# Attention scores by bands of 32 rows per head: exponentials of 1024 columns, maxima from single banks

**Trace summary.** How to read it: one execution, slowest core, us unless ns; L and a number is a source line. 1 busy time by engine, 2 the same in 40 slices (tenths; PEclk the granted TensorE clock), 3 DMA queues, 4 the chain that set the end, 5 groups by cost and what they waited for, 6 DMA issues and landing times.

```text
span 592.9 us, 12821 instructions
## 1 busy us (share of the span) xinstructions
PE 551.4 (93%) x5043; PEld 318.6 (54%) x5043; DVE 444.1 (75%) x811; ACT 397.4 (67%) x774; POOL 196.8 (33%) x193
## 2 busy tenths in 40 slices
PE   6798899998999989999999998899999999999994
PEld 4433333333333333333333344469889898898974
DVE  3889879996798967989897258746767868677541
ACT  2587789987888878898888830044665646655651
POOL 3058030024420063400158010240735626346234
PEclk9999999999999999999999999999999999999998
DMA  8600000000000000000000004122735556356133
GB/s 280 241 2 1 1 1 3 2 1 38 2 36 2 2 37 1 37 2 1 37 38 2 36 19 140 34 60 72 163 112 117 144 136 148 108 107 163 16 36 35
DMA packets 23807, 35.80 MB, mean 60 GB/s; under 512 B 3459, under 2 KB 16196, under 8 KB 23620
## 3 DMA queue, kind: packets, MB, share of 16 engines
q1 hardware_dynamic: 17604, 26.59, 13.8%
q0 software_dynamic: 6144, 8.39, 8.3%
HBM read 26.59 MB, written 8.39 MB: 59 GB/s over the span
## 4 chain that ended last, share of the span: by engine, by line
PE 67%; DVE 18%; ACT 5%; issue 4%; POOL 3%; DMA 1%; POOLq 0%; ACTq 0%; DVEq 0%; SPq 0%
PE ps L1719 15%; PE ps L1726 15%; PE ps L1488 12%; DVE mquart L1016 11%; PE ps L1475 6%; PE ps L1454 6%; PE ps L1384 2%; ACT probs L741 2%; PE ps L1345 2%; POOL xn L528 2%; PE ps L1360 1%; PE ps L1697 1%; PE ps L1672 1%; ACT osb L641 1%; PE ps L1513 1%
## 5 line engine op out<-in xcount | busy, mean ns | idle before, releaser
L1016 DVE TENSOR_REDUCE mquart<-ps 128x2 f32<-128x802 f32 x256 | 241.9, 988 | 33.4 <-PE ps L1454 30.2
L741 ACT ACTIVATE probs<-ps 128x512 f32<-128x512 f32 (+1 forms) x416 | 222.9, 599 | 24.0 <-PE ps L1475 20.8
L1488 PE MATMUL ps<-probs,vp 128*32 128x256 f32 (+1 forms) x1664 | 132.7, 391 | 4.5 <-ACT osb L641 4.5
L1454 PE MATMUL ps<-kpad,qrows 64*128 64x401 bf16 x512 | 90.6, 337 | 3.7 <-DVE mquart L1016 3.1
L1475 PE MATMUL ps<-qfull,kpad 64*128 64x256 bf16 (+1 forms) x832 | 89.8, 272 | 2.8 <-ACT x L762 0.9
L1313 DVE TENSOR_TENSOR h1l<-hf,h1h 128x512 fp32r<-128x512 f32 x64 | 44.4, 693 | 56.0 <-ACT hf L868 56.0
L867 ACT ACTIVATE h1h<-ps,b1T 128x512 fp32r<-128x512 f32 x64 | 44.0, 687 | 53.8 <-PE ps L1719 53.6
L1726 PE MATMUL ps<-w2h,h1h 128*128 128x256 f32 x256 | 73.8, 288 | 2.2 <-DVE h1l L1313 1.5
L1726 PE MATMUL ps<-w2l,h1h 128*128 128x256 f32 x256 | 72.4, 283 | 0.0
L1726 PE MATMUL ps<-w2h,h1l 128*128 128x256 f32 x256 | 72.3, 283 | 0.0
L1475 PEld LDWEIGHTS ps<-qfull,kpad 64*128 64x128 bf16 (+1 forms) x832 | 38.9, 96 | 48.2 <-ACT probs L741 25.1
(11 more groups left out here) (198 smaller groups left out, 682.3 us busy)
## 6 DMA issues: line engine op xcount, KB each, us to landing
w1raw<-in_L_ffn_w SPq DMA_DIRECT2D x16, 512.0 KB, 4.6
w2raw<-in_L_ffn_w SPq DMA_DIRECT2D x16, 512.0 KB, 4.7
xs<-in_x SPq DMA_DIRECT2D x4, 512.0 KB, 7.7
ctx_sb<-in_ctx SPq DMA_DIRECT2D x3, 512.0 KB, 5.8
out<-xs SPq DMA_DIRECT2D x3, 512.0 KB, 2.6
x_rows<-x SPq DMA_DIRECT2D x3, 512.0 KB, 2.6
b2b<-in_L_ffn_b SPq DMA_DIRECT2D x1, 1024.0 KB, 11.1
out<-xs SPq DMA_DIRECT2D x2, 256.0 KB, 2.0
```

What stands on the lines that cost most here:

```text
L741: nc.scalar.activation(out_p, ps[0:w, next_bank(), :], ACT.Exp, scale=float(SCALE)).then_inc(s_ex, 1)
L1016: nc.vector.tensor_reduce(mquart[:, u % 2, t, a, :, kq], ps[:, b:b + 2, 0:MAXW], AX.X, ALU.max).then_inc(s_mr, 1)
L1454: last = mm(ps[:, bank + b, 0:MAXW], qrows[band(b), g, q:q + P], kpad[band(b), g, a, lo:lo + MAXW], start=True, stop=True)
L1488: last = mm(ps[32 * hh:32 * hh + 32, PV, 0:UW], vp[0:w, kt, g, hh, :], probs[0:w, step % PROBS, hh, :], start=(kt == 0), stop=(kt == NKT - 1))
```

**Old kernel.**

| | us |
|---|---|
| median of 3 runs | 595.37 (594.85 to 595.54) |
| the profiled execution's own time | 594.75 |
| its span in the profile | 592.9 |
| busy in the span: TensorE, VectorE, ScalarE, GpSimd | 551.4, 444.1, 397.4, 196.8 |
| VectorE reductions of the max tiles, x256 | 241.9 |
| ScalarE exponentials, x416 | 222.9 |

**Reference program.**

```python
q, k, v = heads(layernorm(x) @ Wq + bq), heads(ctx @ Wk + bk), heads(ctx @ Wv + bv)   # 8 heads of 4
attn = softmax(q @ k.T / sqrt(32))                                  # 8 x 2048 x 1601
x = x + tanh(g_xattn) * (merge(attn @ v) @ Wo + bo)
scores = softmax(layernorm(x) @ router_w + router_b)                # 2048 x 8
G, idx = top_k(scores.T, 512)                                       # 512 tokens for each of 8 experts
h1 = relu(toks[idx] @ w1 + b1); eo = h1 @ w2 + b2                   # 256 -> 1024 -> 256
x = x + tanh(g_ffn) * scatter_add(eo * G)
```

**Modification.** Each score matmul contracts over the 32 rows of one head alone. `kbands` holds the keys unpadded; `kturned` is a copy with the two halves of 64 partitions exchanged, and `qturned` a copy of the lower 64 rows of the queries in the upper 64, all three made by DMA where a copy is needed. Scores use rows 0 to 63 and maxima rows 64 to 127. A max tile is one head: one matmul, one bank, one reduction of 401 columns; there are 32 of them for each unit, in three rotating banks, spread three key tiles ahead. The scores of a key tile fill two adjacent banks, and one exponential of 1024 columns reads both; two such pairs rotate. The split of the queries of chunks 1 to 3 moves from ScalarE to GpSimd as a whole, the padding operations on VectorE and ScalarE go, the first stage's copies of weights are merged into fewer instructions, and some side work is tied to other key tiles. The first loop over the max tiles does its side work after every second tile.

```diff
-TILES = UQ * 2 * QUARTERS
-LEAD = 4
+TILES = UQ * 2 * QUARTERS * 2
+LEAD = 3
...
-        kpad = ar("kpad", [P, NG, 2, KEYS], BF16)
+        kbands = ar("kbands", [P, NG, KEYS], BF16)
+        kturned = ar("kturned", [P, NG, KEYS], BF16)
...
-        qfull = ar("qfull", [P, NG, CW], BF16)
+        qturned = ar("qturned", [P, NG, 2, CW], BF16)
+        qfull = ar("qfull", [P, NG, 2, CW], BF16)
...
-        krows = ar("krows", [P, 2, CW], BF16)
...
 
-            return n % 3
+            return 2 * (n % 2)
 
         def dve_bank(n):
 
-            return 3 + 2 * (n % 2)
-
-        def band(p):
-
-            return slice(64 * p, 64 * p + 64)
...
+            return 4 + n % 3
+
+        def score_band(p):
+
+            return slice(32 * p, 32 * p + 32)
+
+        def max_band(b):
+
+            return slice(64 + 32 * b, 64 + 32 * b + 32)
+
+        def half_tile(j):
+
+            a, j = divmod(j, TILES // 2)
+            return 1 - a, j // (2 * QUARTERS), j // 2 % QUARTERS, j % 2
+
+        def place_of(head):
+
+            return 2 * (head % 2) + head // 2
+
+        PLACE = 11
...
+        O_THIS, O_LAST, BACK_AT, WO_AT = (2, 4), (0, 4), (0, 7), (0, 12)
         XN_AT, Q_AT = ((0, 9), (0, 11)), ((1, 3), (1, 6))
-        X2_AT, ROUTER_AT = ((2, 6), (2, 8)), ((2, 10), (2, 12))
+        X2_AT, ROUTER_AT = ((2, 6), (2, 7)), ((2, 9), (2, 12))
...
-        LN1_AT, LN2_AT = ((0, 0), (0, 1), (0, 2), (0, 3)), ((1, 2), (1, 3), (1, 4), (1, 5))
+        LN1_AT = {(u, NKT - CT + t): (c, t) for c, u in ((2, 1), (3, PER_CHUNK + 1)) for t in range(CT)}
+        LN2_AT = ((1, 4), (1, 5), (1, 6), (1, 7))
...
 
+            def turn_keys(j, g):
+
+                lo, w = KB[j]
+                sp.wait_ge(s_rows, BLOCKS.index(("k", j, g)) + 1)
+                sp.dma_start(kturned[64:P, g, lo:lo + w], kbands[0:64, g, lo:lo + w]).then_inc(s_kup[g], 16)
+                sp.dma_start(kturned[0:64, g, lo:lo + w], kbands[64:P, g, lo:lo + w]).then_inc(s_kdown[g], 16)
+
+            def turn_queries(c, g):
+
+                sp.wait_ge(s_rows, rows_of(c, g))
+                if c > 1:
+                    sp.wait_ge(s_mm, TILES * (PER_CHUNK * (c - 2) + PARTS * (g + 1)))
+                sp.dma_start(qturned[64:P, g, c % 2, :], qrows[0:64, g, CW * c:CW * c + CW]).then_inc(s_qt[NG * (c % 2) + g], 16)
+
...
+            def split_queries(c, g, n):
+
+                pool.wait_ge(s_t1, n)
+                pool.wait_ge(s_xf, n + 1)
+                nc.gpsimd.tensor_scalar(c1[:, :], xf[:, g, :], cst[:, C_MASK:C_MASK + 1], None, ALU.mult).then_inc(s_c1, 1)
+                split_rest(pool, nc.gpsimd, n, g, CW)
+                pool.wait_ge(s_t1, n + 1)
+                nc.gpsimd.tensor_scalar(c2[:, :], t1[:, :], cst[:, C_MASK + 1:C_MASK + 2], None, ALU.mult).then_inc(s_c2, 1)
+                split_rows(pool, nc.gpsimd, n, CW, qrows[:, g, CW * c:CW * c + CW])
 
...
                 mask = C_MASK + 2 * (kind == "k")
-                nc.scalar.activation(c1[:, 0:w], ps[:, bank, 0:w], ACT.Identity, bias=biasneg[:, col:col + 1],
-                                     scale=cst[:, mask:mask + 1]).then_inc(s_c1, 1)
+                if n < len(BLOCKS):
+                    nc.scalar.activation(c1[:, 0:w], ps[:, bank, 0:w], ACT.Identity, bias=biasneg[:, col:col + 1],
...
-            def pad_k1(j):
-
...
-            def exp(u, kt, p):
+            def exp(u, kt):
 
                 w = kt_rows(kt)
                 step = NKT * u + kt
-                act.wait_ge(s_sc, 2 * step + p + 1)
-                if p == 0:
-                    at_least(act, s_pv, step + 1 - PROBS)
-                out_p = probs[0:w, step % PROBS, 2 * p:2 * p + 2, :].rearrange("p h q -> p (h q)")
-                nc.scalar.activation(out_p, ps[0:w, next_bank(), :], ACT.Exp, scale=float(SCALE)).then_inc(s_ex, 1)
+                act.wait_ge(s_sc, step + 1)
+                at_least(act, s_pv, step + 1 - PROBS)
+                bank = next_bank()
+                nc.scalar.activation(probs[0:w, step % PROBS, :, :].rearrange("p h q -> p (h q)"),
+                                     ps[0:w, bank:bank + 2, :].rearrange("p b q -> p (b q)"), ACT.Exp, scale=float(SCALE)).then_inc(s_ex, 1)
...
+                at_least(act, s_sc, NKT * (u + 1 - PER_CHUNK))
+                take(qfull[0:64, g, :, UW * h:UW * h + UW], ps[0:64, next_bank(), :].rearrange("p (v q) -> p v q", v=2), s_qf)
...
-                    if c + 1 < NC and (r, kt - 2) in Q_AT:
-                        split_middle(NKB + NG * (c + 1) + Q_AT.index((r, kt - 2)), "q", CW)
...
-                for b in range(2):
-                    last = nc.vector.tensor_scalar(kpad[:, 0, b, lo:lo + w], krows[:, j % 2, 0:w],
-                                                   cst[:, C_HEAD + b:C_HEAD + b + 1], None, ALU.mult)
-                last.then_inc(s_kpad0, 1)
+                split(j, j % 2, w, 2, kbands[:, 0, lo:lo + w])
...
             def max_tile(n):
 
                 u, j = divmod(n, TILES)
-                t, a, kq = j // (2 * QUARTERS), j // QUARTERS % 2, j % QUARTERS
+                a, t, kq, b = half_tile(j)
                 dve.wait_ge(s_mm, n + 1)
-                b = next_bank()
-                nc.vector.tensor_reduce(mquart[:, u % 2, t, a, :, kq], ps[:, b:b + 2, 0:MAXW], AX.X, ALU.max).then_inc(s_mr, 1)
+                nc.vector.tensor_reduce(mquart[:, u % 2, t, a, b, kq:kq + 1], ps[:, next_bank(), 0:MAXW], AX.X, ALU.max).then_inc(s_mr, 1)
...
-                if n >= 3:
-                    pe.wait_ge(*act_readers[n - 3])
+                if n >= 2:
+                    pe.wait_ge(*act_readers[n - 2])
...
-                if n >= 2:
-                    pe.wait_ge(*dve_readers[n - 2])
+                if n >= 3:
+                    pe.wait_ge(*dve_readers[n - 3])
...
-                t, a, kq = j // (2 * QUARTERS), j // QUARTERS % 2, j % QUARTERS
+                a, t, kq, b = half_tile(j)
...
-                if n < 4:
-                    pe.wait_ge(s_kpad0, n + 1)
+                if n == 0:
                     pe.wait_ge(s_xf, 4)
-                if (c, g, h, j) == (0, 1, 0, 0):
-                    pe.wait_ge(s_kpad1, 4)
...
+                if h == 0 and j == TILES // 2:
+                    if c == 0:
+                        pe.wait_ge(s_kup[g], 64)
+                    pe.wait_ge(s_qt[NG * (c % 2) + g], 16 * (c // 2 + 1))
                 bank = next_dve((s_mr, n + 1))
-                lo, q = MAXSTEP * kq, CW * c + UW * h + P * t
-                for b in range(2):
-                    last = mm(ps[:, bank + b, 0:MAXW], qrows[band(b), g, q:q + P], kpad[band(b), g, a, lo:lo + MAXW], start=True, stop=True)
-                last.then_inc(s_mm, 1)
+                lo, q = MAXSTEP * kq, UW * h + P * t
+                rows = max_band(b)
+                queries = qrows[rows, g, CW * c + q:CW * c + q + P] if a else qturned[rows, g, c % 2, q:q + P]
+                keys = (kbands if a else kturned)[rows, g, lo:lo + MAXW]
+                mm(ps[:, bank, 0:MAXW], queries, keys, start=True, stop=True).then_inc(s_mm, 1)
 
             def place_max(u):
 
@@ -1460,32 +1494,38 @@
                 q = CW * c + UW * h
                 pe.wait_ge(s_mp, u + 1)
                 bank = next_act((s_qf, u + 1))
-                mm(ps[:, bank, 0:UW], ident_bf[:, :], qrows[:, g, q:q + UW], start=True, stop=False, skip_group_check=True)
-                for t in range(UQ):
-                    last = mm(ps[:, bank, P * t:P * t + P], mparts[:, t, :, :].rearrange("p h r -> p (h r)"), ident_bf[:, :],
-                              start=False, stop=True, skip_group_check=True)
+                for v in range(2):
+                    mm(ps[0:64, bank, UW * v:UW * v + UW], ident_bf[:, 64 * v:64 * v + 64], qrows[:, g, q:q + UW],
+                       start=(v == 0), stop=False, skip_group_check=True)
+                    for t in range(UQ):
+                        last = mm(ps[0:64, bank, UW * v + P * t:UW * v + P * t + P], mparts[:, t, 2 * v:2 * v + 2, :].rearrange("p h r -> p (h r)"),
+                                  ident_bf[:, :], start=False, stop=True, skip_group_check=True)
                 last.then_inc(s_mpl, 1)
 
-            def scores(u, kt, p):
+            def scores(u, kt, p, v, bank):
 
                 c, g, h, r = unit(u)
                 w = kt_rows(kt)
-                bank = next_act((s_ex, 2 * (NKT * u + kt) + p + 1))
-                for b in range(2):
-                    last = mm(ps[0:w, bank, UW * b:UW * b + UW], kpad[band(p), g, b, P * kt:P * kt + w],
-                              qfull[band(p), g, UW * h:UW * h + UW], start=True, stop=True)
-                last.then_inc(s_sc, 1)
+                if (c, h, kt, p, v) == (0, 0, 0, 0, 1):
+                    pe.wait_ge(s_kdown[g], 64)
+                rows = score_band(p)
+                return mm(ps[0:w, bank, UW * v:UW * v + UW], (kturned if v else kbands)[rows, g, P * kt:P * kt + w],
```

(102 more changed lines are left out.)

49 lines of the change are left out of this document (17 added, 32 removed).

**Estimate beforehand.** No one engine bound the kernel before; VectorE would set the pace after. Savings of about 7 us (15 units), 1 (last unit) and 2 (start) made about 10, of which 8 were kept: 587.5 us, range 576 to 604.

**Effect.** The edit cost 1.3% of the run time.

The changed kernel takes 602.49 us (602.03 to 604.72, four runs) beside 595.41 us of the kernel before (594.85 to 595.54): 1.0126 times as long, with a 95% interval from 1.0104 to 1.0149. It is 7.1 us slower. The profiled execution took 602.03 us, with a span of 600.2 us.

What follows compares the result with a forecast made beforehand.

Steps and rivals of the forecast that it cites:

- The price of a single-bank reduction: VectorE in the attention: a reduction of one bank costs about 0.50 us, 32 a unit 16.0 against 14.6 to 15.1.
- The way to a slower time that the prediction named: VectorE: a single-bank reduction costs 0.57 us, a unit needs 19.3, kernel near 608 us; slower by over 0.2% given 0.27.
- at 4% idle a unit takes 18.0 us: 15 units save about 7 us: Attention units with maxima: 18.0 us each instead of about 18.5, with VectorE idle 4%; about 7 us saved over 15.
- what VectorE needs: VectorE in each attention unit: 17.1 to 17.5 us, with 1.1 us of side work, so it sets the pace.
- the 29 us of idle time: VectorE in the attention before: idle 29.1 us ahead of 199 reductions, mostly for TensorE, which the change should cut.
- Nothing changes: The prediction said nothing changes behind the attention; it gave no term for the clock.
- The start: Start of the attention: saves about 2 us, since 0.62 us of padding after each key block goes.
- ScalarE's gain: ScalarE in the attention: 0.96 us for 1024 columns, 12.5 us a unit instead of 14.0; the queries' split leaves too.
- The last unit: Last attention unit, without maxima: saves about 1 us.
- these bands and the third bank: Attention: four row bands on TensorE and three banks, with a less loaded ScalarE, should cut VectorE's 29.1 us idle.

**Why the prediction was wrong.**

The forecast was 587.5 us, 8 less than before, from a shorter unit: 18.0 us where the mean was 18.5, with VectorE idle for 4% of it. The kernel got 7.1 us slower. The main cause is the split of each max reduction of two banks into two of one bank. Done alone in the kernel before it cost 7.8 us (602.93 against 595.10 us); taken back in the changed kernel in time alone, by reading 375 of 401 columns, it gave back 7.0 (595.54 us, against 602.49), although the granted clock was no higher.

- **The price of a single-bank reduction was right.** The forecast was 0.50 us each and 16.0 for a unit; measured 0.499 (255.6 us over 512). The way to a slower time that the prediction named, 0.57 us each, is not what happened: 0.565 is how long each record lasts, while 0.499 is how far they are apart.
- **The step that failed is "at 4% idle a unit takes 18.0 us: 15 units save about 7 us".** The forecast of what VectorE needs, 17.1 to 17.5 us for a unit, was right: in the kernel after VectorE is busy 256.3 us in the 15 units with maxima, 17.1 for each. But it is idle for 11% of them and not for 4%, and they take 19.1 us on the average, where they took 18.8:

```profile
51.00:338.00 287.00, 267.72 (x3103) 96.56 (x3100) 256.28 (x586) 222.79 (x257) 100.95 (x88) 0.98 0.07 25
```

  The forecast weighed VectorE's need against the mean unit, and took the 29 us of idle time as room for it. But the idle time lies in the units with much side work. A unit with little of it took 15.4 us, and there VectorE was already full. The busy times by stretch: first of the kernel before in a light unit, then in a heavy one of 22.2 us, then of the kernel after in a light one:

```profile
108.00:122.00 14.00, 13.98 (x181) 5.15 (x185) 13.67 (x18) 13.16 (x26) 0.00 (x0) 1.00 0.01 3
```

```profile
123.00:145.00 22.00, 18.73 (x213) 7.83 (x213) 17.04 (x29) 16.70 (x33) 10.85 (x8) 1.00 0.05 20
```

```profile
116.00:131.00 15.00, 14.19 (x180) 4.97 (x175) 14.44 (x33) 12.22 (x14) 0.00 (x0) 1.00 0.01 3
```

  Before, VectorE is busy 13.67 of 14 us in the light unit, 98%, and 17.04 of 22 in the heavy one, 77%, where the mean over 200 us said 88%. The 32 single-bank reductions and 0.5 us of other work keep it busy for 16.1 us in a light unit now, and the unit took 16.6. The split alone made it 16.1. Light units are not all of it: of the 7.7 us that the split alone added up to the end of the attention, 1.6 lie ahead of the first exponential and 4.5 in the six units (0, 2, 3, 7, 11, 13) in which VectorE had been busy 96% or more.
- **"Nothing changes" for the clock was assumed without being said.** TensorE had 1.2 GHz for about 14 us of the attention, where it had 2.4 GHz throughout before. Ahead of the first of these stretches it waited, 2.13 us busy of 3 in the kernel after:

```profile
50.00:53.00 3.00, 2.13 (x19) 0.58 (x17) 2.91 (x11) 2.25 (x3) 1.46 (x4) 1.00 0.70 265
```

  What this cost is an estimate of about 4 us. The three units that hold the falls became 2.1, 2.1 and 2.0 us longer, and with the split alone, at the full clock, the same units became 1.1, 0.5 and 0.8 longer, which leaves 3.8 us. Runs of one kernel at different mean clocks lay 3.5 to 3.8 us apart for each 0.01, by which the fall from 0.996 to 0.983 (medians of the runs) would be 4.5 us; but the first slope hangs on one slower run of four, the second on two of ten.

  Waits alone do not explain the falls, at least not the first: the kernel before with two reductions was busy 2.15 us of 3 at the same place (48 to 51 us) and 8.1 of the 10 from 50 to 60 us, and kept 1.00. Nor do transfers explain the second: ahead of it, from 94 to 97 us, the DMA engines were 2% busy. The Trainium skill, in TensorE: Matmul & The Clock Gate, section "A second HAM failure mode: psum-queue depth-cycling", describes a kernel that idles briefly between groups of matmuls as it goes round its PSUM banks, and so loses the clock again and again. The trace of the changed kernel has three falls too, but no run shows that such gaps are their cause. Matmuls of 32 rows seem to be part of it. With the max matmuls of five units issued twice at 32 rows the clock was at 0.52 over 25 us in which TensorE counted as fully busy; with as many fillers of 128 rows in their place it stayed at 1.00. But 32 rows in the max matmuls of the kernel before left it at 1.00 too, in three runs of four. In the last unit of the changed kernel, which has no max matmuls and scores of 32 rows, the clock was at the lower level for 17 us or more in three variants that were traced (max matmuls twice, narrow exponentials, 375 columns); scores of 32 rows were never tried by themselves. What exactly lowers the clock stays open.
- **The start was to save 2 us and lost 3.1.** The padding operations went, but the first exponential starts at 51.3 us instead of 48.2. The split of the reductions alone accounts for 1.6 (49.8 us). For the rest the trace offers, not tested, the last step of the maxima, which lasts 1.17 us where it lasts 0.19 before, while GpSimd runs an instruction of 1.15 us.
- **ScalarE's gain was smaller and bought little.** Forecast 0.96 us for 1024 columns, measured 1.00 (207.9 us over 208), against 0.536 for 512: 15 us less in all, not 24. With two narrow exponentials in the changed kernel each unit at full clock stayed within 0.25 us, and the ten of them together took 1.3 us longer.
- **The last unit** was to save 1 us and saved 0.8.

What the change did gain is seen in the units with all the side work: the four of chunk 2 (units 8 to 11), at full clock, take 74.9 us where they took 76.8, although the last of them is 1.2 longer. One gain is seen on TensorE. Scores and maxima now lie on different row bands, and their matmuls start together, where the max matmuls started 0.22 us behind the scores. First the kernel before, then the kernel after:

```profile
109.80 0.39 PE L1475 MATMUL ps<-qfull,kpad 64*128 64x256 bf16 x4
110.02 0.34 PE L1454 MATMUL ps<-kpad,qrows 64*128 64x401 bf16 x2
```

```profile
120.21 0.34 PE L1489 MATMUL ps<-kturned,qturned 32*128 32x401 bf16 x1
120.21 0.28 PE L1512 MATMUL ps<-qfull,kbands 32*128 32x256 bf16 x2
```

The forecast counted on these bands and the third bank to cut VectorE's idle time, and where VectorE was full there was none to cut. The sum, an estimate: 595.4 + 7 (reductions) + 4 (clock) - 4 (the rest) = 602.4. The last term was not measured; it is what makes the sum come out. Which part of the rest gains, the split of the queries on GpSimd, the matmuls that start together or the new places of side work, was not isolated.

**What to carry to other kernels.**

Where stages alternate, an engine's mean idle share is no room: look for the stretch with the least side work, and ask what the dearer instruction does there. An engine that is 98% busy in the lightest units pays most of an added fixed cost there, whatever its mean idle share, and splitting an instruction to fit the banks of another engine buys that engine's gain with it. Before giving TensorE narrower matmuls, look at the granted clock and at the height of the matmuls beside them; both can cost more than the narrower form saves.

**What the runs showed of the hardware.**

- Reductions of 802 and of 401 columns out of PSUM follow each other at 0.945 and 0.499 us over a whole kernel, while their records last 0.988 and 0.565: about 0.05 of each overlaps the next. A sum by mean durations would have put the 512 small ones at 289 us, where they took 255.6.
- TensorE stayed at 1.2 GHz for 24 us in which it counted as busy throughout, on score matmuls of 32 rows beside the products with the values (345 to 369 us of the changed kernel with two narrow exponentials, granted clock 0.50).
- Max matmuls of 32 rows next to score matmuls of 64 cost 8.1 us more over the kernel than 64 beside 64, at the same clock: 0.33 us from the start of the one group to that of the next instead of 0.22.
- Max matmuls of 32 rows on rows 64 to 127 and score matmuls of 32 rows on rows 0 to 63 start within 0.01 us of each other where the maximum comes first.
- The last unit took 14.5 us at 2.4 GHz in the changed kernel, and 21.3 us with 17 of them at 1.2 GHz in the one that issues the max matmuls of five other units twice.
